# Layer 1's attention: each head's probabilities divided by their sums on GpSimd before they are transposed, a pair's value products issued together, and the query, key and value projection reordered by halves of the heads

### Which function is being tuned?

```python
H, HD = (16, 64)
shift = jax.nn.silu(t) @ W_ada.T + b_ada
h = _ln(x, ln1_g, ln1_b) + shift
qkv = (h @ Wqkv.T).reshape(b, n, 3, H, HD)
q = _ln(qkv[:, :, 0].transpose(0, 2, 1, 3), qn_g, qn_b)
k = _ln(qkv[:, :, 1].transpose(0, 2, 1, 3), kn_g, kn_b)
v = qkv[:, :, 2].transpose(0, 2, 1, 3)
scores = jnp.einsum('bhnd,bhmd->bhnm', q, k) / jnp.sqrt(jnp.float32(HD))
attn = jax.nn.softmax(scores, axis=-1)
o = jnp.einsum('bhnm,bhmd->bhnd', attn, v)
o = o.transpose(0, 2, 1, 3).reshape(b, n, H * HD)
x = x + o @ Wout.T
tok = x.reshape(-1, d)
gate = jax.nn.softmax(tok @ Wgate.T, axis=-1)
...
```

### Which lines change?

In layer 1, VectorE inverts the sums of each head as soon as its exponentials are done, and GpSimd multiplies the head's probabilities by them in place, in four pieces of 128x512, before they are transposed. The transposes of the sums, the copies of them, and GpSimd's copies of sums and values go away; ScalarE copies the pair's output out of PSUM where VectorE multiplied it by the sums. A third probability buffer comes in, and a head is transposed two steps after its scores, no longer one. The value products of a pair stand together in every second step, between its last score and the second half of its transposes; before, each step had one half of a pair's products in two places. The projection does the queries and keys of the first eight heads, then those of the last eight, then all values; the stacks are filled in the same halves, ScalarE takes over every second scaling, and the gate of the sequence before moves into the projection. The loops over sequences and heads of layer 1 are unrolled.

```diff
                    wq1buf[:, 2 * RB:3 * RB], wout1_flat[:, 0:RB]]
         SLOTS0 = len(probsT0)
-        probsT1 = [ring[:, 2 * RB:3 * RB], ring[:, 3 * RB:4 * RB], w0buf[:, 0:RB], w0buf[:, RB:2 * RB]]
-
-        sum_rep, sum_T = [w0buf[:, 2 * RB + QT * D + d:2 * RB + QT * D + d + CH] for d in (0, CH)]
-        v_heads = v_now[:, 0:4 * QT * HD1].rearrange("p (h q w) -> p h q w", h=4, q=QT)
+        probsT1 = [w0buf[:, 0:RB], w0buf[:, RB:2 * RB], ring[:, 2 * RB:3 * RB], ring[:, 3 * RB:4 * RB]]
+
+        probs1 = [probs[0], probs[1], sb("probs_c", [P, RB])[:, :]]
 
         split0 = [part.bitcast(bf16).rearrange("p (m l) -> p m l", m=4)
...
+            head = t - lag
+            return head // 2 if 0 <= head < H and head % 2 == 1 else None
 
...
+            def score(t, q):
+                n = b * H + t
+                if q == 0 and t == 0:
+                    nc.tensor.wait_ge(a.stack, (b + 1) * STACK1)
+                    nc.tensor.wait_ge(p1["qn"], (b + 1) * NS)
+                if q == 0 and t == H // 2:
+                    nc.tensor.wait_ge(a.rest_hi, (b + 1) * STACK1_REST)
+                    nc.tensor.wait_ge(a.rest_lo, (b + 1) * STACK1_REST)
+                if n > 0:
+                    nc.tensor.wait_ge(a.ex, (n - 1) * QT + q + 1)
+                nc.tensor.matmul(PS[:, q, :], q16[:, t, q * P:(q + 1) * P], k16[:, t, :], start=True, stop=False)
+                nc.tensor.matmul(PS[:, q, :], q16[:, t, q * P:(q + 1) * P], kl_stack[:, t, :],
+                                 start=False, stop=True).then_inc(a.s, 1)
+
+            def turn_probs(t, kt):
+                n = b * H + t
+                if t == 0 and kt == 0:
+                    nc.tensor.wait_ge(p1["f_even"], (b + 1) * NS // 2)
+                    nc.tensor.wait_ge(p1["f_odd"], (b + 1) * NS // 2)
+                if kt == 0:
+                    nc.tensor.wait_ge(a.nm, (n + 1) * QT)
+                if 2 * n + kt // 2 > 0:
+                    nc.tensor.wait_ge(a.free[kt % 2], 2 * n + kt // 2)
+                for q in range(QT):
+                    mm = nc.tensor.transpose(PS[:, 4 + kt % 2, q * P:(q + 1) * P],
+                                             probs1[t % 3][:, q * L + kt * P:q * L + (kt + 1) * P], ident[:, :])
+                mm.then_inc(a.t, 1)
+
+            def weigh_values(pr, kt):
+                m, n = b * PAIRS + pr, b * H + 2 * pr
+                if kt == 0:
+                    nc.tensor.wait_ge(a.vs, (b + 1) * 2 * QT)
+                    if m > 0:
+                        nc.tensor.wait_ge(a.o, m)
+                nc.tensor.wait_ge(a.free[kt % 2], 2 * (n + 1) + kt // 2 + 1)
+                for h in range(2):
+                    head = 2 * pr + h
+                    mm = nc.tensor.matmul(PS[h * HD1:(h + 1) * HD1, 6, :], vals[:, kt, head * HD1:(head + 1) * HD1],
+                                          probsT1[head % 4][:, kt * L:(kt + 1) * L],
+                                          start=(kt == 0), stop=(kt == QT - 1))
+                mm.then_inc(a.pv, 1)
+
+            for t in range(STEPS1):
+                if t < H:
+                    score(t, 0)
+                    score(t, 1)
+                    score(t, 2)
+                if 2 <= t <= H + 1:
+                    turn_probs(t - 2, 0)
+                    turn_probs(t - 2, 1)
+                if t < H:
+                    score(t, 3)
+                if pair_of(t, 3) is not None:
+                    for kt in range(QT):
+                        weigh_values(pair_of(t, 3), kt)
+                if 2 <= t <= H + 1:
+                    turn_probs(t - 2, 2)
+                    turn_probs(t - 2, 3)
...
+        def evac1(eng, b, t, kt):
             a = at[1]
-            if kt < 2:
-                eng.wait_ge(a.pv, s.last_pair - 1 + C2)
-            eng.wait_ge(a.t, (s.n - 1) * QT + kt + 1 + CS)
-            dst, src = probsT1[s.last_slot][:, kt * L:(kt + 1) * L], PS[:, 4 + kt % 2, :]
+            n = b * H + t
+            if t >= 4:
+                eng.wait_ge(a.pv, (b * PAIRS + (t - 4) // 2) * QT + kt + 1)
+            elif t >= 2:
+                eng.wait_ge(a.rest_lo, (b + 1) * STACK1_REST)
+            eng.wait_ge(a.t, n * QT + kt + 1)
+            dst, src = probsT1[t % 4][:, kt * L:(kt + 1) * L], PS[:, 4 + kt % 2, :]
             if eng is nc.scalar:
-                nc.scalar.activation(dst, src, ACT.Copy).then_inc(a.ea, 1)
+                nc.scalar.activation(dst, src, ACT.Copy).then_inc(a.free[kt % 2], 1)
             else:
-                nc.vector.tensor_copy(dst, src).then_inc(a.ed, 1)
+                nc.vector.tensor_copy(dst, src).then_inc(a.free[kt % 2], 1)
...
+            def exponential(t, q):
+                n = b * H + t
+                if q == 0 and t == 0:
+                    nc.scalar.wait_ge(a.rest_hi, (b + 1) * STACK1_REST)
+                    nc.scalar.wait_ge(p1["lo"], (b + 1) * NS)
+                if q == 0 and n >= 3:
+                    nc.scalar.wait_ge(a.t, (n - 2) * QT)
+                if q == 0 and n >= 4:
+                    nc.scalar.wait_ge(a.ri, n - 3)
+                nc.scalar.wait_ge(a.mx, n * QT + q + 1)
+                nc.scalar.activation(probs1[t % 3][:, q * L:(q + 1) * L], PS[:, q, :], ACT.Exp,
+                                     bias=negmax[:, t % 2, q:q + 1], scale=1.0,
+                                     accum_out=rsum[:, t % 4, q:q + 1]).then_inc(a.ex, 1)
+
+            def copy_out(pr):
+                m = b * PAIRS + pr
+                nc.scalar.wait_ge(a.pv, (m + 1) * QT)
+                nc.scalar.activation(oT[:, pr, :], PS[:, 6, :], ACT.Copy).then_inc(a.o, 1)
+
+            for t in range(STEPS1):
+                if t < H:
+                    exponential(t, 0)
+                    exponential(t, 1)
+                if 2 <= t <= H + 1:
+                    evac1(nc.scalar, b, t - 2, 0)
+                if pair_of(t, 4) is not None:
+                    copy_out(pair_of(t, 4))
+                if t < H:
+                    exponential(t, 2)
+                    exponential(t, 3)
+                if 2 <= t <= H + 1:
+                    evac1(nc.scalar, b, t - 2, 3)
...
+            def maximum(t, q):
+                n = b * H + t
+                if n >= 2:
+                    nc.vector.wait_ge(a.ex, (n - 2) * QT + q + 1)
+                nc.vector.wait_ge(a.s, n * QT + q + 1)
+                nc.vector.tensor_reduce(negmax[:, t % 2, q:q + 1], PS[:, q, :], AX.X, ALU.max,
+                                        negate=True).then_inc(a.mx, 1)
+
+            def invert(t):
+                n = b * H + t
+                nc.vector.wait_ge(a.ex, (n + 1) * QT)
+                if n >= 4:
+                    nc.vector.wait_ge(a.nm, (n - 3) * QT)
+                nc.vector.reciprocal(rinv[:, t % 4, :], rsum[:, t % 4, :]).then_inc(a.ri, 1)
+
+            for t in range(STEPS1):
+                if t < H:
+                    maximum(t, 0)
+                if 1 <= t <= H:
+                    invert(t - 1)
+                if t < H:
+                    maximum(t, 1)
+                if 2 <= t <= H + 1:
+                    evac1(nc.vector, b, t - 2, 1)
+                if t < H:
+                    maximum(t, 2)
+                    maximum(t, 3)
+                if 2 <= t <= H + 1:
+                    evac1(nc.vector, b, t - 2, 2)
...
+            for t in range(H):
+                n = b * H + t
+                nc.gpsimd.wait_ge(a.ri, n + 1)
+                for q in range(QT):
+                    p = probs1[t % 3][:, q * L:(q + 1) * L]
+                    nc.gpsimd.tensor_scalar(p, p, rinv[:, t % 4, q:q + 1], None, ALU.mult).then_inc(a.nm, 1)
...
+        def out1_pe(b, q):
+            a = at[1]
+            if q == 0:
+                nc.tensor.wait_ge(a.o, (b + 1) * PAIRS)
+            for j in range(JT):
+                mm = nc.tensor.matmul(PS[:, 2 + q, 0:D], oT[:, j, q * P:(q + 1) * P], wout1[:, j, :],
+                                      start=(j == 0), stop=(j == JT - 1))
+            mm.then_inc(a.pr, 1)
...
+        CHUNKS1 = (0, 2, 1, 3)
 
         def where1(n):
 
-            cc, q = n // QT, n % QT
+            cc, q = CHUNKS1[n // QT], n % QT
             return cc // 2, (cc % 2) * (G8 // 2), q
...
+            nc.tensor.wait_ge(ln[2].hT, (b + 1) * C)
+            for n in range(NS + 3):
+                if n < NS:
+                    q, at_col_ = n % QT, CHUNKS1[n // QT] * CH
+                    if n >= 4:
+                        nc.tensor.wait_ge(p1["qn"], b * NS + n - 3)
+                    elif n == 2 and b > 0:
+                        nc.tensor.wait_ge(a.xa, b * QT)
+                    for c in range(C):
+                        mm = nc.tensor.matmul(PS[:, n % 4, :], hT[:, c, q * P:(q + 1) * P],
+                                              wqkv1[:, c, at_col_:at_col_ + CH], start=(c == 0), stop=(c == C - 1))
+                    mm.then_inc(p1["mm"], 1)
+                if n == 2 and b > 0:
+                    tokens_pe(b - 1)
```

(196 more changed lines are left out.)

122 lines of the change are left out of this document (27 added, 95 removed).

### What did one profiled run look like?

The page is one execution under the profiler, slowest core; times in us unless marked ns, Lnnn a source line. Parts: engine busy times, 40 slices in busy tenths (PEclk is TensorE's granted clock), DMA queues, the critical chain, the costliest instruction groups (busy, mean ns, idle before and its releaser), DMA issues.

```text
span 1459.0 us, 21618 instructions
## 1 busy us (share of the span) xinstructions
PE 1264.5 (87%) x6360; PEld 762.3 (52%) x6360; DVE 883.2 (61%) x1869; ACT 747.9 (51%) x1530; POOL 318.5 (22%) x317
## 2 busy tenths in 40 slices
PE   4798998999899789799998999899998999318996
PEld 2465565655566454454644546455554555206885
DVE  5695397298379537476376654766557673574330
ACT  1694495387459315666256653567445663002231
POOL 4341152042134004111040111411113110002232
PEclk9899999999999999899999999999999999658999
DMA  2721500500420304500054000720008100503452
GB/s 96 136 100 39 93 1 9 123 1 2 88 43 1 118 0 81 94 1 0 1 107 96 0 0 0 136 65 0 0 0 162 41 0 0 188 0 88 145 180 51
DMA packets 72883, 83.34 MB, mean 57 GB/s; under 512 B 6946, under 2 KB 68210, under 8 KB 72436
## 3 DMA queue, kind: packets, MB, share of 16 engines
q1 hardware_dynamic: 69300, 76.19, 22.6%
q0 software_dynamic: 3520, 6.37, 2.0%
HBM read 44.71 MB, written 12.65 MB: 39 GB/s over the span
## 4 chain that ended last, share of the span: by engine, by line
PE 63%; DVE 17%; issue 7%; DMA 4%; ACT 4%; SPq 3%; POOL 1%; DVEq 0%; ACTq 0%; POOLq 0%
PE PS L434 8%; PE PS L418 8%; PE PS L956 7%; DVE ring L745 6%; PE PS L796 4%; PE PS L900 4%; PE PS L1304 4%; PE PS L906 4%; PE PS L406 4%; PE PS L1286 4%; PE PS L408 3%; PE PS L619 3%; DMA kl_stack<-ring 3%; SPq L1058 3%; PE PS L631 3%
## 5 line engine op out<-in xcount | busy, mean ns | idle before, releaser
L487 ACT ACTIVATE ring<-PS,negmax 128x512 f32<-128x512 f32 x256 | 174.2, 685 | 67.1 <-DVE negmax L514 59.6
L703 ACT ACTIVATE ring<-ring,negmax 128x512 f32<-128x512 f32 x256 | 170.7, 715 | 66.2 <-DVE negmax L745 64.9
L514 DVE TENSOR_REDUCE negmax<-PS 128x1 f32<-128x512 f32 x256 | 164.7, 682 | 42.7 <-PE PS L408 42.5
L781 POOL TENSOR_SCALAR kl_stack<-vals,tscale 128x2048 f32<-128x2048 f32 x64 | 126.8, 1982 | 244.7 <-DVE negmax L745 244.6
L745 DVE CUSTOM_DVE_ANT_0 ring<-PS,kl_stack 128x512 f32<-128x512 f32 x256 | 161.6, 686 | 11.5 <-PE PS L606 9.9
L418 PEld LDWEIGHTS PS<-ident,ring 128*128 128x128 f32 x1024 | 117.0, 144 | 65.4 <-issue 49.3
L619 PEld LDWEIGHTS PS<-ident,ring 128*128 128x128 f32 x1024 | 116.0, 143 | 61.6 <-issue 32.4
L619 PE MATMUL PS<-ident,ring 128*128 128x128 f32 x1024 | 139.5, 281 | 10.0 <-ACT ring L703 4.7
L418 PE MATMUL PS<-ident,ring 128*128 128x128 f32 x1024 | 140.4, 281 | 0.8 <-ACT ring L487 0.2
L406 PE MATMUL PS<-k_stack,q_stack 128*128 (+1 forms) x256 | 103.8, 405 | 29.4 <-DMA kl_stack<-ring 19.5
L956 PE MATMUL PS<-wq1buf,hT 128*128 128x512 f32 x256 | 120.2, 600 | 1.0 <-ACT hT L267 1.0
(11 more groups left out here) (173 smaller groups left out, 2307.1 us busy)
## 6 DMA issues: line engine op xcount, KB each, us to landing
q_stack<-ring SPq DMA_DIRECT2D x16, 512.0 KB, 8.2
k_stack<-ring SPq DMA_DIRECT2D x32, 256.0 KB, 7.5
kl_stack<-ring SPq DMA_DIRECT2D x32, 256.0 KB, 8.7
q_stack<-qk_parts SPq DMA_DIRECT2D x96, 64.0 KB, 3.2
k_stack<-qk_parts SPq DMA_DIRECT2D x96, 64.0 KB, 3.3
qk_parts<-wq1buf SPq DMA_DIRECT2D x16, 256.0 KB, 2.8
q_stack<-in_L_cond_fc1s SPq DMA_DIRECT2D x4, 1024.0 KB, 5.1
q_stack<-in_L_cond_fc2s SPq DMA_DIRECT2D x4, 1024.0 KB, 8.2
```

The source lines that it names most:

```text
L487: nc.scalar.activation(p, PS[:, q, :], ACT.Exp, bias=negmax[:, s.slot % 2, q:q + 1], scale=1.0, accum_out=rsum[:, s.slot, q:q + 1]).then_i ...
L514: nc.vector.tensor_reduce(negmax[:, par, q:q + 1], PS[:, q, :], AX.X, ALU.max, negate=True).then_inc(a.mx, 1)
L703: nc.scalar.activation(p, p, ACT.Exp, bias=negmax[:, n % 2, q:q + 1], scale=-1.0).then_inc(a.ex, 1)
L781: nc.gpsimd.tensor_scalar(bias_ring[:, n % 2 * RB:(n % 2 + 1) * RB], dist, tscale[:, t:t + 1], -1.0, ALU.mult, ALU.mult).then_inc(a.bias, 1)
```

### What were the times without the change?

| | |
|---|---|
| time, median of 3 runs | 1464.59 us (1463.95 to 1465.87) |
| profiled execution, its own time | 1460.79 us |
| span of the profile | 1459.0 us |
| TensorE (PE) busy | 1264.5 us (87%) |
| VectorE (DVE) busy | 883.2 us (61%) |
| ScalarE (ACT) busy | 747.9 us (51%) |
| GpSimd (POOL) busy | 318.5 us (22%) |
| chain that ended last, by engine | PE 63%, DVE 17%, issue 7%, DMA 4%, ACT 4%, SPq 3% |

### What was predicted before the run?

The prediction took TensorE to bound layer 1's heads; -23 us from the key-stack wait and +14 us from a longer wait in the pairs summed to -9 us, 1456 us. No full range was given, only a slower case of 1482 us.

### Faster or slower?

Change in run time: +5.0%.

The changed kernel takes 1537.41 us (median of 4 runs, 1536.76 to 1539.91) against 1464.27 us before (median of 4): a ratio of 1.050, 95% interval 1.0484 to 1.052. It is 5% slower. Its profiled span is 1535.0 us, 76 us more than before.

A forecast was written before the change was run, and what follows sets the result against it.

The forecast's parts named there:

- GpSimd is no bound: Layer 1's heads: from a 128x256 copy at 0.40 us, four pieces of twice the size need about 3.2 of 6 us.
- The way to slower that it named: First exponentials still wait for the stacks' last transfers and the pair's wait is nearer 2 us, giving 1482 us; no chance given.
- The wait in the step without value products: Every second step, TensorE's third transposed block awaits ScalarE's copy: about 1.1 us a pair, +14 us over some 28 pairs.
- handing over: In the step without value products, about 0.5 us by estimate, added to 3.4 us from first score through copy.
- the two exponentials with their accumulator readings: In the step without value products, before ScalarE's copy: priced at 2 x 0.89 us.
- The stage between the heads: Stacks leave in halves during projection, so TensorE's 5.74 us wait at a sequence's start goes, four times: -23 us.
- the wait for the key stack: TensorE's 5.74 us wait at a sequence's start, expected to go four times: -23 us.

### Why was the prediction wrong?

**The main cause.** The change is slower because GpSimd's multiplication with a single operation takes 1567 ns for 128x512. Four of them are 6.2 us a head, and TensorE cannot transpose a head before they are done. A pair of heads now takes 13.78 us, of which GpSimd is busy for 12.35, where it took 11.93 before. With a second operation added to the same instruction, times 1.0, the piece took 692 ns (called the short multiplications from here on), a pair 11.63 us and the kernel 1438.93 us in place of 1537.41, 1.75% below the kernel before. With nearly all of the multiplications left out it took 1438.15 us.

Not all of the loss is in the steady pairs. From the second sequence's first score to its first value products pass 24.7 us with the slow multiplications and 17.5 with the short ones, since GpSimd works through three heads, 18.5 us, before TensorE gets there. First the changed kernel's chain of waits (the work that ended last, followed back from each instruction to what released it; start, us, what), then the line that answers to its last with the short multiplications:

```profile
791.17 12.35 POOL ring L472 x8
803.52 6.17 POOL probs_c L472 x4
...
811.26 3.58 PE PS L360 x16
```

```profile
781.34 3.58 PE PS L360 x16
```

**The step that failed: "GpSimd is no bound".** The prediction took GpSimd's price from a copy of 128x256 that lasted 0.40 us, and made of it 3.2 us for a head's four pieces, against about 6 us that the head has. The real 6.2 us are double that. A copy is another instruction, and nothing in the trace before showed a multiplication in the form that the change uses: layer 0's, 128x2048 in 1.98 us, has two operations. The trace before could not give this number. But it could have told that the number was unknown.

Nor does every head have 6 us. The prediction itself put the value products into every second step; in the other step the time is shorter. With the short multiplications a head's four pieces start at 640.98 us there and its transposes at 645.12:

```profile
640.98 2.69 POOL L472 TENSOR_SCALAR probs_c<-probs_c,rinv 128x512 f32<-128x512 f32 x4 [4.52 <-DVE rinv L448]
...
645.12 1.04 PE L347 MATMUL PS<-ident,probs_c 128*128 128x128 f32 x8
```

That leaves 4.1 us for a head, so by this estimate a piece above about 1.0 us already lengthens the pair. The slow pieces overrun the 4.1 us by 2.1, and the pair is 13.78 - 11.63 = 2.15 us longer. The prediction's 3.2 us would have fitted; a price of twice the copy's by column would not, and that belonged in the range.

The Trainium skill, page "GPSIMD Engine Reference", section "4.1 Engine selection", calls one-input elementwise operations on GpSimd roughly line-rate, where it gives two-input ones as about twice as slow as VectorE's. By the runs here that is so of the form with two operations, 692 ns beside the 679 ns of VectorE's maximum over 128x512. The form with one operation, 1567 ns, does not agree with it.

**The way to slower that it named** was first exponentials that still wait for the stacks' last transfers, and a TensorE wait behind ScalarE's copy of nearer 2 us a pair, for 1482 us. Neither happened. The first score followed the last value projection without a gap, its exponentials waited for a maximum and for no transfer, and the wait for the copy was 0.73 us a pair, in the changed kernel and with the short multiplications alike. The changed kernel's other wait in a pair, 1.92 us, was for GpSimd.

**The wait in the step without value products** was right in kind: TensorE's third block of transposes waits for ScalarE's copy behind two exponentials. It was expected to be 1.1 us a pair and measured 0.73 with the short multiplications: from the step's first score (639.40 us) to the transposes that waited (642.90) are 3.50 us, where the prediction had 3.9. Its 0.5 us for handing over came from no row, but about that much was there: the first exponential starts at 640.91, 1.51 us after the score, where two matmuls and a maximum were priced at 1.03. Too large were the two exponentials with their accumulator readings, priced at 1.78 us: the second starts at 641.59 and the copy at 642.25, 1.34 us after the first began, so the readings added next to nothing.

**A gain that was missed.** The prediction gave the value products the same price in one piece as in four groups. In the kernel before, the value products stood in four groups of 4 matmuls, 1.01 us each and so 4.04 us a pair; in one piece, the 16 take 3.58 us. Here are the transposes of the sums and one group of value products of the kernel before, in the chain of waits, and the piece of the kernel with the short multiplications:

```profile
638.59 0.44 PE PS L444 x4
...
642.80 1.01 PE PS L434 x4
```

```profile
646.59 3.58 PE PS L360 x16
```

That is 0.46 us a pair, beside 0.44 us for the transposes of the sums. Together they outweigh the 0.73 us of waiting. So the change without its slow instruction makes a pair 0.30 us shorter (11.63 against 11.93; 0.13 of it is not accounted for), where the prediction had it 0.5 us longer.

**The stage between the heads** was expected to give 5.74 us a sequence by the wait for the key stack alone, four times, 23 us. The four waits of the kernel before were 4.95, 5.74, 4.43 and 4.35 us, 19.5 in all; the prediction took one of them for all. They went away, but the stage before the second sequence became only 3.5 us shorter, 74.45 us before and 70.97 after, from the output projection to the next first score: TensorE's busy time there rose from 66.70 to 67.97 us and its other idle time by 1.0. The values, half of which had stood between the tiles of queries and keys, all come behind them now; whether that is the reason was not tested. The two stages behind it became 2.1 us shorter each. For the first sequence nothing came of it: its first score stands at 592.2 us before and 592.25 after.

**The sum, as measured.** All four sequences, cut at each first score and each start of an output projection (us, from the traces of the kernel before, of the changed kernel, and of the changed kernel with the short multiplications):

| | before | changed | short |
|---|---|---|---|
| up to the first score | 592.2 | 592.25 | 593.0 |
| heads, four sequences | 415.8 | 493.75 | 395.6 |
| three stages between | 220.6 | 213.0 | 213.0 |
| from the last output projection to the end | 230.4 | 236.0 | 234.7 |
| span | 1459.0 | 1535.0 | 1436.2 |

So the slow multiplications' kernel loses 78 us in the heads and 5.6 behind them, and gains 7.7 in the stages between: 76 us. With the short multiplications the heads gain 20.2 us and the stages 7.7, while the part behind loses 4.3 and the part ahead 0.8: 22.8 us. Of the 20.2 us the pairs explain about 4 x 8 x 0.30 = 9.6; the rest lies at the starts and ends of the heads and was not taken apart. At such a start the kernel before lost more than its wait: after the 5.74 us its first score took 0.58 us, with a granted clock of 0.51 from 768 to 774 us, and takes 0.38 now. What made the part behind the last output projection longer was not traced. By the medians the net of everything but the slow form is -24 us where the prediction had -9, and not by its terms: the stages gave -7.7 where the wait for the stack was to give -23, and the heads -20 where a longer wait was to cost +14. The single-operation form costs 98 us and alone turned the change around.

**The clock** carries a small part. In the slow heads the granted clock falls at times: it was 0.86 from 822 to 834 us, in which one pair's value products took 5.16 us and not 3.58; from 826 to 828 us it was 0.50, the level of 1.2 GHz, and from 830 to 832 us 1.00, that of 2.4. Just before, TensorE had waited 1.93 us for GpSimd. But in another pair TensorE waited as long, 1.92 us until 644.55, and the clock stayed at 1.00, so what made it fall is not shown. At the end of the same heads it fell after a wait of 3.22 us, and the value products took 5.54 us. These two pieces are 3.5 of the 24.8 us by which the second sequence's heads are longer than with the short multiplications, where all value products of that chain take 3.58 to 3.61 us. Over the second sequence's heads the granted clock was 0.94 with the slow multiplications and 1.00 with the short ones, and TensorE's busy time 96.75 and 89.55 us.

The stage that holds the first of these pairs, and the value products of both in the chain of waits, from the changed kernel:

```profile
822.00:834.00 12.00, 10.38 (x50) 4.97 (x50) 4.54 (x9) 5.09 (x15) 8.92 (x6) 0.86 0.00 1
```

```profile
825.11 5.16 PE PS L360 x16
...
896.04 5.54 PE PS L360 x16
```

### What carries over to other kernels?

When work moves onto an engine that was idle, price it by the very instruction that it will run, operations and operands included, and not by a copy of like size; if no trace has that instruction, say that its price is unknown and ask at which price the engine becomes the bound. Work that price out from the shortest step in which the work must be done, and not from an average: here a head had about 6 us on average, but 4.1 in every second step. For float32 multiplications of a tensor by a scalar on GpSimd, try a second operation that changes nothing: here it made each one 2.3 times faster, and the kernel 6% faster. Judge the load of such an engine by the stage in which it works: GpSimd was busy for 43% of the span and for 90% of a pair (12.35 of 13.78 us).

### What was unexpected in the hardware?

GpSimd's multiplication of a tensor by one scalar per partition costs, in float32 over 128 partitions, 2.5 ns a column with one operation (443 ns for 64 columns, 1567 for 512) and 0.84 ns with two (692 ns for 512, 1982 for 2048). A multiplication by 1.0 and an addition of 0.0 as the second operation gave the same 692 ns, and whether it writes in place made no difference (1567 and 1562 ns). Sixteen value matmuls in one piece took 3.58 us on TensorE, in four groups 4 x 1.01 us; the reason was not looked for.
